# VectorE multiplies half of every fourth tile; ScalarE copies the other half of its g from PSUM and GpSimd multiplies it

## The chip, the cores and the metric

One NeuronCore of a Trainium2 chip. The metric is the device time in microseconds of one execution; a kernel's time is the median of its runs. In the profile PE is TensorE, DVE VectorE, ACT ScalarE, POOL GpSimd and SP the sync engine, which here only issues transfers.

## What is computed

One layer on x of 2 x 1024 tokens by 256 channels: layer norm, then the sum of x, a selective state space block (Mamba) and a mixture of 64 experts (128 inner units, 6 chosen for each token) with a shared expert. The part that the change touches is the state space recurrence over time, for 2 batches, 256 channels d and 64 states n:

```python
def step(h, inp):
    dt, b, xt, c = inp
    dA = jnp.exp(dt[:, :, None] * A)
    h = dA * h + dt[:, :, None] * b[:, None, :] * xt[:, :, None]
    y = jnp.einsum('bdn,bn->bd', h, c)
    return (h, y)
```

Below, dt is the step size and g = dt * xt, both rows over time for one batch and channel.

## The kernel before

A tile i holds two channels with their 64 states on the 128 partitions, and one batch's 1024 time steps along the free axis; 256 tiles make up the recurrence. Tiles run in 8 blocks of 32 (`body(it)`, it = 0 to 7, step s = 0 to 31; PRE = 1, so NPRE = 32; LATE = 231). For one tile:

- TensorE spreads the row dt of the two channels over the 128 partitions, into PSUM: `spread(0)` and `spread(1)` for the two halves of the time axis, from three bf16 parts of each value (PK) with a selection matrix (L1304). They go to banks 0/1 or 2/3 by the tile's parity (`bcast_dt`, two steps ahead, after scan i-2 is done, since that scan read the same banks).
- ScalarE makes exp(A dt) in place (`decay`, L834; semaphore `a_ready`).
- U = g * B is made in SBUF, a tile with four slots. Before the change, for tiles 32 to 230: tiles with i % 4 = 0 or 2 on GpSimd with rows of g fetched by DMA (X<-g_d); tiles with i % 4 = 1 on GpSimd from GS, which ScalarE copied in two halves from PSUM bank 5 (`bcast_ga`, L875); tiles with i % 4 = 3 (`half_g`) on VectorE from PSUM bank 4, in two halves (`bcast_g`, `product`, L1127): half 0 three tiles ahead, behind scan i-3, half 1 behind scan i-1. The remaining tiles (`two_g`) use banks 4 and 5 at once and one product of 1024 (L1122).
- VectorE runs the scan h = a h + U over 1024 steps (L1143), the result into H, which holds two groups of eight tiles.
- After eight tiles TensorE contracts H with C into PSUM bank 7 (`y_rows`, L1293), in three portions in the steps s % 8 = 1, 3 and 5 of the next group (YPART), and ScalarE copies it to YS (`evac_group`, L847) in step s % 8 = 5, behind the step's other work.

Beside it, in even steps from tile 36 on, pairs of expert slots are computed: TensorE's second layer of pair n-2 into bank 6 (L1390), first layer of pair n-1 into bank 4 (L1363), transposes of pair n into bank 6 (L1371); ScalarE copies the output to YO (L891), makes Relu and Square (L863, L867) and copies the transposes to XT (L870). The transposes wait for the YO copy, since both are in bank 6. Every eighth pair is left out (REST), so groups of eight tiles alternate between full ones and ones with a pair missing. There are 80 pairs.

Every engine takes its instructions strictly in the order of its program. In step s that order is, on TensorE: dt pair of tile s+2; g of VectorE's tile; in odd steps the copies' spread of g; the experts' matmuls (even s); y rows; in even steps the copies' spread. On ScalarE: exponential of tile s+2, experts' copies, copies of g, YS. On VectorE: scan s, product half 1 for tile s+1, product half 0 for tile s+3. GpSimd: product of tile s+4, which waits for scan s.

Of the kernel before, what the change touches and what calls it, by code (L numbers as in the profile page):

```python
# [17 lines left out]
P = 128  # L18
T = 2048
NBATCH = 2  # L20
# [41 lines left out]
def state_space_and_experts(nc, x, xprojT, dtT, vecs, A_l, outT, gateT, gbias, w_up, w_down, w_exp, out):  # L62
# [5 lines left out]
    with ctx:  # L68
        def sb(name, shape, dt=f32):
            return ctx.enter_context(nc.sbuf_tensor(name, shape, dt))  # L70
# [28 lines left out]
        U = sb("U", [P, 4, L])  # L99
        GS = sb("GS", [P, 2, L])  # L100
        PK = sb("PK", [P, NPK, 512], bf16)
        sel = sb("sel", [P, SUB, P], bf16)
# [177 lines left out]
        def by_gpsimd(it, c):  # L280

            if isinstance(it, int):
                return sum(not vector_tile(i) for i in range(it * SL + c))
            return (it - PRE) * (SL // 4 * 3) + c // 4 * 3 + min(c % 4, 3)

# [41 lines left out]
        def copy_step(i, k):  # L327

            return {(NPRE + 1, 0): 28, (NPRE + 1, 1): 29, (NPRE + 5, 0): 30}.get((i, k), i - 8 + 2 * k)

        def copies(it, s):

            n = it * SL + s if isinstance(it, int) else 3 * SL + s
            return [(k, i - n + s) for i in range(n, n + 10) for k in range(2)
                    if NPRE <= i < LATE and i % 4 == 1 and copy_step(i, k) == n]

# [244 lines left out]
        def _(pool):  # L581
# [46 lines left out]
            def body(it):  # L628
                for s in range(SL):
                    c = s + GLEAD  # L630
                    if not beyond(it, c) and on_gpsimd(it, c):
                        rows = gslot[dma_slot(c)] if g_rows_dma(it, c) else GS[:, act_slot(c), :]
                        if g_rows_dma(it, c):
                            pool.wait_ge(s_gs[dma_slot(c)], (by_dma(it, c) - dma_slot(c)) * 32 // NGS + 32)
                        else:
                            pool.wait_ge(g_copied, 2 * by_act(it, c) + 2)
                        pool.wait_ge(scan_done, it * SL + c - 3)
                        b = c // PAIRS % NBATCH
                        nc.gpsimd.tensor_tensor(U[:, c % 4, :], rows, B2[:, b * L:(b + 1) * L],  # L639
                                                ALU.mult).then_inc(u_pool, 1)  # L640
                    i = it * SL + c - NPRE
                    if 0 <= i < 4 * (DEFER // 3) and i % 4 != 2:
                        scatter(TT * TOPK - DEFER + i // 4 * 3 + min(i % 4, 2))
# [75 lines left out]
        def _(act):  # L719
# [129 lines left out]
            def body(it, moe):  # L849
                for s in range(SL):  # L850
# [20 lines left out]
                    for k, c in copies(it, s):  # L871
                        act.wait_ge(ga_bcast, 2 * by_act(it, c) + k + 1)
                        if k == 0 and not (isinstance(it, int) and it * SL + c - 8 < NPRE):
                            act.wait_ge(u_pool, by_gpsimd(it, c - 8) + 3)
                        nc.scalar.copy(GS[:, act_slot(c), 512 * k:512 * k + 512], ps[:, 5, :]).then_inc(g_copied, 1)  # L875
                    if it == BLK - 1 and s in (20, 21):
# [30 lines left out]
        def _(dve):  # L907
# [209 lines left out]
            def product(it, c, k):  # L1117

                b = c // PAIRS % NBATCH
                if two_g(it, c):  # L1120
                    dve.wait_ge(g_bcast, 2 * by_vector(it, c) + 2)
                    V.tensor_tensor(U[:, c % 4, :].rearrange("p (a c) -> p a c", a=2), ps[:, 4:6, :],  # L1122
                                    B2[:, b * L:(b + 1) * L].rearrange("p (a c) -> p a c", a=2), ALU.mult)\
                        .then_inc(g_used, 2)
                else:
                    dve.wait_ge(g_bcast, 2 * by_vector(it, c) + k + 1)
                    V.tensor_tensor(U[:, c % 4, 512 * k:512 * k + 512], ps[:, 4, :],  # L1127
                                    B2[:, b * L + 512 * k:b * L + 512 * k + 512], ALU.mult).then_inc(g_used, 1)

            def scan(it, s):  # L1130
                i = it * SL + s
                if isinstance(it, int) and i == GRP:
                    dve.wait_ge(parts_stored, 16 * 24)
                    dve.wait_ge(g_stored, 16 * 4)
                if s % GRP == 0:

                    dve.wait_ge(y_filled, at_least_0(it * 4 + s // GRP - 1))
                if on_gpsimd(it, s):
                    dve.wait_ge(u_pool, by_gpsimd(it, s) + 3)
                else:  # L1140
                    dve.wait_ge(g_used, 2 * by_vector(it, s) + 2)
                dve.wait_ge(a_ready, i + 1)
                V.tensor_tensor_scan(H[:, (s // GRP % 2) * GRP + s % GRP, :],  # L1143
                                     a_tile(s), U[:, s % 4, :], 0.0, ALU.mult, ALU.add).then_inc(scan_done, 1)

            def body(it, moe):
                for s in range(SL):
                    scan(it, s)
                    if not beyond(it, s + 1) and half_g(it, s + 1):
                        product(it, s + 1, 1)  # L1150
                    if not beyond(it, s + ULEAD) and not on_gpsimd(it, s + ULEAD):
                        product(it, s + ULEAD, 0)
# [34 lines left out]
        def _(pe):  # L1187
# [125 lines left out]
            def bcast_g(it, c, k):  # L1313
                v = by_vector(it, c)
                parts_for(it, c)
                if two_g(it, c):
                    pe.wait_ge(g_used, 2 * v)
                    if it * SL + c >= LATE:
                        pe.wait_ge(moe_relu, NPAIR)
                        pe.wait_ge(g_copied, 2 * by_act(BLK, 0))  # L1320
                    spread(2, c, 4)
                    spread(3, c, 5).then_inc(g_bcast, 2)
                else:
                    pe.wait_ge(g_used, 2 * v + k)
                    spread(2 + k, c, 4).then_inc(g_bcast, 1)

            def bcast_ga(it, c, k):
                a = by_act(it, c)
                parts_for(it, c)
                if isinstance(it, int) and it * SL + c == NPRE + 1:  # L1330
                    pe.wait_ge(g_used, 2 * NPRE)
                if k or not isinstance(a, int) or a:
                    pe.wait_ge(g_copied, 2 * a + k)
                spread(2 + k, c, 5).then_inc(ga_bcast, 1)

            def body(it, moe):
                for s in range(SL):
# [3 lines left out]
                    if not beyond(it, s + DLEAD):  # L1341
                        bcast_dt(it, s + DLEAD)
                    for k, c in ((1, s + 2), (0, s + GLEAD)):
                        if not beyond(it, c) and half_g(it, c):
# [5 lines left out]
                    if s % 2 == 1:  # L1350
                        for k, c in copies(it, s):
                            bcast_ga(it, c, k)
                    if done is not None:
                        second_layer(done, pairs_until(n - 1))
                    if middle is not None:

                        c = s + 3 - s % 4
                        pe.wait_ge(g_used, 2 * by_vector(it, c) + 1 + s % 4 // 2)
                        pe.wait_ge(moe_xT, middle + 1)
# [19 lines left out]
                    if it == 0 and s % 2 == 0 and SH_LAST + s // 2 < 2 * TT:  # L1379
                        shared_step(SH_LAST + s // 2)  # L1380
                    if s % 2 == 0:
                        for k, c in copies(it, s):
                            bcast_ga(it, c, k)

# [24 lines left out]
            pe.wait_ge(g_used, 2 * by_vector(BLK, 0))  # L1409
            pe.wait_ge(g_copied, 2 * by_act(BLK, 0))  # L1410
            pe.wait_ge(moe_out, NPAIR + 2)
# [49 lines left out]
```

## Time and profile before

| | us |
|---|---|
| median of 3 runs (lowest, highest) | 998.32 (996.9, 1007.28) |
| the profiled execution, its span | 1004.18, 1002.4 |
| busy VectorE / TensorE | 898.6 (90%) / 738.0 (74%) |
| busy GpSimd / ScalarE | 628.2 (63%) / 559.4 (56%) |

The first 184 us prepare (norm, projections, routing), then the 256 tiles run until 978.6 us, and from about 850 us on VectorE also sums the experts' outputs. Busy times are averages over these parts; the order of events in one group of eight tiles can only be read from the timelines. A matmul's record shows start and modelled end; starts are the safer measure.

### The profile page before, as it was taken

What the parts mean: (1) busy time and instruction counts of PE and PEld (TensorE: products, weight loads), DVE (VectorE), ACT (ScalarE), POOL (GpSimd) and SP (SyncE); (2) the same over time, 40 slices, a digit from 0 to 9 for tenths busy, and PEclk for the clock granted to TensorE, in tenths of its full rate; (3) what the DMA queues carried; (4) which work ended last, traced back from release to release, by engine and by line L of the source; (5) the groups of instructions that cost most, each with busy time, mean ns of one, the idle gap of its engine ahead of it and who ended that gap; (6) DMA issues with size and microseconds to landing.
All of it is one profiled execution on the core that took longest, in us unless ns stands there. A gap on an engine that the chain in (4) does not pass through costs nothing.

```text
span 1002.4 us, 18897 instructions
## 1 busy us (share of the span) xinstructions
PE 738.0 (74%) x6728; PEld 464.8 (46%) x6728; DVE 898.6 (90%) x758; ACT 559.4 (56%) x833; POOL 628.2 (63%) x412
## 2 busy tenths in 40 slices
PE   2947664585557989998798999989889985424338
PEld 2624343152125666655565665656655652112116
DVE  7689899889989999999899999999989999999994
ACT  3553125433336878777687877788777773212220
POOL 5161558877788656665666667666656667577760
PEclk9979797676577999999899999999999995555558
DMA  9659602535549999999999999999999965263332
GB/s 329 212 182 342 206 6 88 202 114 172 175 152 243 252 283 274 281 257 268 278 285 255 289 288 297 284 265 288 257 256 290 305 193 163 77 177 100 104 94 90
DMA packets 178206, 217.32 MB, mean 217 GB/s; under 512 B 50465, under 2 KB 137378, under 8 KB 177890
## 3 DMA queue, kind: packets, MB, share of 16 engines
q1 hardware_dynamic: 168898, 190.93, 67.4%
q0 software_dynamic: 9216, 25.18, 8.0%
q8 instruction: 56, 0.92, 0.4%
q14 instruction: 36, 0.29, 0.1%
HBM read 144.61 MB, written 71.30 MB: 215 GB/s over the span
## 4 chain that ended last, share of the span: by engine, by line
PE 45%; DVE 27%; issue 12%; ACT 7%; SPq 4%; DMA 3%; POOL 2%; DVEq 0%; ACTq 0%; POOLq 0%
PE ps L1293 18%; DVE H L1143 8%; PE ps L1304 6%; PE ps L1390 6%; PE ps L1363 5%; DVE U L1122 4%; DVE XN L1166 3%; ACT ps L834 3%; PE ps L1371 3%; DMA WE<-w_exp_dram 2%; PE ps L1406 1%; ACT YO L891 1%; DVE H L1048 1%; SPq L429 1%; PE ps L1243 1%
## 5 line engine op out<-in xcount | busy, mean ns | idle before, releaser
L1143 DVE TENSOR_TENSOR_SCAN H<-ps,U 128x1024 f32<-128x1024 f32 x256 | 581.6, 2283 | 38.0 <-ACT ps L834 31.9
L834 ACT ACTIVATE ps<-ps,Acur 128x1024 f32<-128x1024 f32 x256 | 278.9, 1090 | 243.4 <-PE ps L1304 242.0
L639 POOL TENSOR_TENSOR U<-X,B 128x1024 f32<-128x1024 f32 x100 | 238.0, 2380 | 166.5 <-DVE H L1143 107.3
L1304 PE MATMUL ps<-PK,sel 24*128 24x512 bf16 x824 | 154.9, 440 | 176.6 <-DVE H L1143 138.7
L1293 PE MATMUL ps<-H,CB 128*32 128x128 f32 x4096 | 240.9, 395 | 5.7 <-DVE H L1143 5.7
L1293 PEld LDWEIGHTS ps<-H,CB 128*32 128x32 f32 x4096 | 143.6, 130 | 85.5 <-issue 26.5
L1304 PEld LDWEIGHTS ps<-PK,sel 24*128 24x128 bf16 x824 | 43.0, 93 | 286.0 <-issue 278.6
L639 POOL TENSOR_TENSOR U<-GS,B 128x1024 f32<-128x1024 f32 x50 | 119.5, 2390 | 20.0 <-DVE H L1143 20.0
L713 POOL DMA_INDIRECT WE<-yg_d,slot x96 | 94.2, 981 | 40.9 <-issue 21.6
L625 POOL DMA_INDIRECT xg_d<-XN,slot x96 | 95.5, 995 | 35.5 <-issue 27.6
L1363 PE MATMUL ps<-XT,WE 128*128 128x128 f32 x640 | 94.7, 296 | 6.5 <-DMA WE<-w_exp_dram 6.5
L1363 PEld LDWEIGHTS ps<-XT,WE 128*128 128x128 f32 x640 | 90.9, 208 | 15.2 <-issue 11.4
L1390 PE MATMUL ps<-WE,AS 128*128 128x256 f32 x320 | 93.4, 415 | 0.0
L1122 DVE TENSOR_TENSOR U<-ps,B 128x1024 f32<-128x1024 f32 x57 | 68.6, 1204 | 14.9 <-PE ps L1304 14.9
L1127 DVE TENSOR_TENSOR U<-ps,B 128x512 f32<-128x512 f32 x98 | 65.3, 667 | 4.8 <-PE ps L1304 4.7
L1390 PEld LDWEIGHTS ps<-WE,AS 128*128 128x128 f32 x320 | 55.2, 192 | 22.5 <-issue 18.1
L1371 PE MATMUL ps<-ident,XG 128*128 128x128 f32 x320 | 53.8, 295 | 11.3 <-ACT YO L891 11.2
L875 ACT COPY GS<-ps 128x512 f32<-128x512 f32 x100 | 59.8, 598 | 0.1
L1166 DVE SCALAR_TENSOR_TENSOR XN<-WE,wn,XN 128x256 f32<-128x256 f32 x96 | 46.3, 482 | 8.0 <-DVE XN L1166 0.5
L870 ACT COPY XT<-ps 128x512 f32<-128x512 f32 x80 | 46.1, 577 | 9.7 <-PE ps L1371 8.9
L863 ACT ACTIVATE RL<-ps 128x256 f32<-128x256 f32 x80 | 31.0, 387 | 32.1 <-PE ps L1363 32.0
L891 ACT COPY YO<-ps 128x512 f32<-128x512 f32 x80 | 47.3, 591 | 2.7 <-PE ps L1390 2.6
(172 smaller groups left out, 661.2 us busy)
## 6 DMA issues: line engine op xcount, KB each, us to landing
X<-g_d SPq DMA_DIRECT2D x200, 256.0 KB, 5.9
WE<-w_exp_dram SPq DMA_DIRECT2D x160, 256.0 KB, 4.7
xg_d<-CB SPq DMA_DIRECT2D x20, 1024.0 KB, 10.9
XG<-xg_d SPq DMA_DIRECT2D x80, 256.0 KB, 6.3
yg_d<-YO SPq DMA_DIRECT2D x80, 256.0 KB, 6.0
PK<-pk_d SPq DMA_DIRECT2D x64, 128.0 KB, 5.6
pk_d<-H SPq DMA_DIRECT2D x12, 256.0 KB, 2.8
X<-x_dram SPq DMA_DIRECT2D x4, 512.0 KB, 5.7
```

The lines of the kernel that those rows point to most:

```text
L625: pool.indirect_dma_start(xg_d, bass.IndirectOffsetOnAxis(ap=slot[:, k, t:t + 1].bitcast(u32), axis=0), XN[:, t, :], None).then_inc(scatte ...
L639: nc.gpsimd.tensor_tensor(U[:, c % 4, :], rows, B2[:, b * L:(b + 1) * L], ALU.mult).then_inc(u_pool, 1)
L713: pool.indirect_dma_start(row(n), None, yg_d, bass.IndirectOffsetOnAxis(ap=slot[:, k, t:t + 1].bitcast(u32), axis=0))\
L834: nc.scalar.activation(a_tile(c), a_tile(c), ACT.Exp, scale=Acur[:, b, pair:pair + 1]).then_inc(a_ready, 1)
L1122: V.tensor_tensor(U[:, c % 4, :].rearrange("p (a c) -> p a c", a=2), ps[:, 4:6, :], B2[:, b * L:(b + 1) * L].rearrange("p (a c) -> p a c", ...
L1143: V.tensor_tensor_scan(H[:, (s // GRP % 2) * GRP + s % GRP, :], a_tile(s), U[:, s % 4, :], 0.0, ALU.mult, ALU.add).then_inc(scan_done, 1)
L1166: V.scalar_tensor_tensor(XN[:, t, :], row(n), wn[:, t, k:k + 1], XN[:, t, :], ALU.mult, ALU.add)\
L1293: ins = mm(o, CB[:, b, 16 * j + i, :], hb[:, :, :, 16 * j + i], start=(i == 0), stop=(i == 15))
L1304: return mm(ps[:, bank, :], sel[32 * g:32 * g + ROWS, c % SUB, :], PK[32 * g:32 * g + ROWS, c // SUB % NPK, :], start=True, stop=True)
L1363: ins = mm(ps[:, 4, u * P:(u + 1) * P], W1[:, middle % MBUF, u, k, :], XT[:, u, k, :], start=(k == 0), stop=(k == 1))
L1371: ins = nc.tensor.transpose(ps[:, 6, k * P:(k + 1) * P], XG[:, taken % MBUF, k // 2, k % 2 * P:(k % 2 + 1) * P], ident[:, :])
L1390: ins = mm(ps[:, 6, u * D:(u + 1) * D], AS[:, u, :], W2[:, p % MBUF, u, :], start=True, stop=True)
```

## The change

For tiles with i % 4 = 3 between 32 and 230 (49 of them) VectorE keeps only half 1 of the product. Half 0 goes the way of the tiles with i % 4 = 1: TensorE spreads it into bank 5, ScalarE copies it to a new tile GH, GpSimd multiplies it into U. The three copies for four tiles have a common order (`copied`): half 0 of tile i+2, half 0 of tile i (into GH), half 1 of tile i+2. In the steps with s % 4 = 1 there are now two, and the second one's spread stands at the end of TensorE's step, behind the y rows; in the steps with s % 4 = 3 there is one. The scan of these tiles waits for both VectorE's and GpSimd's half. The core of the diff:

```diff
+        GH = sb("GH", [P, 2, L // 2])
...
         def by_gpsimd(it, c):
-            if isinstance(it, int):
-                return sum(not vector_tile(i) for i in range(it * SL + c))
-            return (it - PRE) * (SL // 4 * 3) + c // 4 * 3 + min(c % 4, 3)
+            return sum(NPRE <= i < LATE for i in range(it * SL + c))
...
+        def copied(it, c, k):
+            i = it * SL + c
+            a = (i + (2 if i % 4 == 3 else 0) - NPRE) // 4
+            return 3 * a if i % 4 == 3 else max(3 * a - 1, 0) + (k if a == 0 else 2 * k)
...
         def copies(it, s):
...
+            found += [(0, i - it * SL) for i in range(n, n + 10)
+                      if NPRE <= i < LATE and i % 4 == 3 and max(i - 6, NPRE - 1) == n]
+            return sorted(found, key=lambda f: copied(it, f[1], f[0]))
...
+                    if not beyond(it, c) and half_g(it, c):
+                        pool.wait_ge(g_copied, copied(it, c, 0) + 1)
+                        pool.wait_ge(scan_done, it * SL + c - 3)
+                        b = c // PAIRS % NBATCH
+                        nc.gpsimd.tensor_tensor(U[:, c % 4, 0:512], GH[:, act_slot(c), :], B2[:, b * L:b * L + 512],
+                                                ALU.mult).then_inc(u_pool, 1)
...
                     for k, c in copies(it, s):
-                        act.wait_ge(ga_bcast, 2 * by_act(it, c) + k + 1)
+                        act.wait_ge(ga_bcast, copied(it, c, k) + 1)
...
-                        nc.scalar.copy(GS[:, act_slot(c), 512 * k:512 * k + 512], ps[:, 5, :]).then_inc(g_copied, 1)
+                        to = GS[:, act_slot(c), 512 * k:512 * k + 512] if on_gpsimd(it, c) else GH[:, act_slot(c), :]
+                        nc.scalar.copy(to, ps[:, 5, :]).then_inc(g_copied, 1)
...
-                    dve.wait_ge(g_bcast, 2 * by_vector(it, c) + k + 1)
-                    V.tensor_tensor(U[:, c % 4, 512 * k:512 * k + 512], ps[:, 4, :],
-                                    B2[:, b * L + 512 * k:b * L + 512 * k + 512], ALU.mult).then_inc(g_used, 1)
+                    dve.wait_ge(g_bcast, 2 * by_vector(it, c) + 2)
+                    V.tensor_tensor(U[:, c % 4, 512:1024], ps[:, 4, :],
+                                    B2[:, b * L + 512:b * L + 1024], ALU.mult).then_inc(g_used, 2)
...
-                if on_gpsimd(it, s):
+                if not two_g(it, s):
                     dve.wait_ge(u_pool, by_gpsimd(it, s) + 3)
-                else:
+                if not on_gpsimd(it, s):
                     dve.wait_ge(g_used, 2 * by_vector(it, s) + 2)
...
-                    if not beyond(it, s + ULEAD) and not on_gpsimd(it, s + ULEAD):
+                    if not beyond(it, s + ULEAD) and two_g(it, s + ULEAD):
                         product(it, s + ULEAD, 0)
...
-                    for k, c in ((1, s + 2), (0, s + GLEAD)):
+                    for k, c in ((1, s + 2),):
...
                     if s % 2 == 1:
-                        for k, c in copies(it, s):
+                        for k, c in copies(it, s)[:1]:
                             bcast_ga(it, c, k)
...
-                        pe.wait_ge(g_used, 2 * by_vector(it, c) + 1 + s % 4 // 2)
+                        pe.wait_ge(g_used, 2 * by_vector(it, c) + s % 4 // 2 * 2)
...
-                    if s % 2 == 0:
-                        for k, c in copies(it, s):
-                            bcast_ga(it, c, k)
+                    for k, c in copies(it, s)[s % 2:]:
+                        bcast_ga(it, c, k)
```

## Rows read from the trace of the kernel before

**Rows 1.** Windows: us, busy PE, PEld, DVE, ACT, POOL, granted clock, DMA share, GB/s
```profile
318.22:805.44 487.22, 440.50 (x4582) 295.39 (x4580) 450.06 (x266) 375.70 (x595) 315.04 (x133) 0.96 1.01 275
```

**Rows 2.** Groups by line, 318.22 to 805.44: busy, mean ns | idle before, releaser
```profile
L1143 DVE TENSOR_TENSOR_SCAN H<-ps,U 128x1024 f32<-128x1024 f32 x178 | 404.4, 2285 | 32.4 <-ACT ps L834 29.7
L639 POOL TENSOR_TENSOR U<-X,B 128x1024 f32<-128x1024 f32 x89 | 211.9, 2381 | 152.8 <-DVE H L1143 97.5 <-DMA X<-g_d 55.3
...
L639 POOL TENSOR_TENSOR U<-GS,B 128x1024 f32<-128x1024 f32 x44 | 105.1, 2390 | 18.8 <-DVE H L1143 18.8
...
L1127 DVE TENSOR_TENSOR U<-ps,B 128x512 f32<-128x512 f32 x88 | 58.7, 667 | 4.8 <-PE ps L1304 4.7
...
L875 ACT COPY GS<-ps 128x512 f32<-128x512 f32 x88 | 52.7, 599 | 0.0
```

**Rows 3.** Timeline of ScalarE, full group: start us, us, what [idle <-releaser]
```profile
550.29 1.09 ACT L834 ACTIVATE ps<-ps,Acur 128x1024 f32<-128x1024 f32 x1 [1.30 <-PE ps L1304]
551.35 0.59 ACT L891 COPY YO<-ps 128x512 f32<-128x512 f32 x1
...
559.96 0.60 ACT L875 COPY GS<-ps 128x512 f32<-128x512 f32 x1
561.00 0.27 ACT L847 COPY YS<-ps 128x128 f32<-128x128 f32 x1 [0.45 <-PE ps L1293]
561.37 1.09 ACT L834 ACTIVATE ps<-ps,Acur 128x1024 f32<-128x1024 f32 x1
...
565.46 0.60 ACT L875 COPY GS<-ps 128x512 f32<-128x512 f32 x1
565.94 1.10 ACT L834 ACTIVATE ps<-ps,Acur 128x1024 f32<-128x1024 f32 x1
```

**Rows 4.** Timeline of VectorE, same group
```profile
541.37 2.29 DVE L1143 TENSOR_TENSOR_SCAN H<-ps,U 128x1024 f32<-128x1024 f32 x1 [0.19 <-ACT ps L834]
543.57 0.67 DVE L1127 TENSOR_TENSOR U<-ps,B 128x512 f32<-128x512 f32 x1
544.15 4.46 DVE L1143 TENSOR_TENSOR_SCAN H<-ps,U 128x1024 f32<-128x1024 f32 x2
...
562.58 2.29 DVE L1143 TENSOR_TENSOR_SCAN H<-ps,U 128x1024 f32<-128x1024 f32 x1
```

**Rows 5.** Timeline of TensorE's matmuls, same group
```profile
549.86 0.39 PE L1304 MATMUL ps<-PK,sel 24*128 24x512 bf16 x2
550.18 1.13 PE L1390 MATMUL ps<-WE,AS 128*128 128x256 f32 x4
...
552.08 0.63 PE L1371 MATMUL ps<-ident,XG 128*128 128x128 f32 x4
552.64 0.51 PE L1304 MATMUL ps<-PK,sel 24*128 24x512 bf16 x4
553.08 2.36 PE L1293 MATMUL ps<-H,CB 128*32 128x128 f32 x40
...
560.88 0.39 PE L1304 MATMUL ps<-PK,sel 24*128 24x512 bf16 x2
...
565.02 0.39 PE L1304 MATMUL ps<-PK,sel 24*128 24x512 bf16 x2 [0.86 <-DVE H L1143]
```

**Rows 6.** Timeline of TensorE, next group, where a pair of experts is left out
```profile
573.78 0.39 PE L1304 MATMUL ps<-PK,sel 24*128 24x512 bf16 x2
574.32 0.47 PE L1304 MATMUL ps<-PK,sel 24*128 24x512 bf16 x2 [0.15 <-ACT RL L863]
574.72 2.36 PE L1293 MATMUL ps<-H,CB 128*32 128x128 f32 x40
```

**Rows 7.** Waits, 318.22 to 805.44: us in total, times, longest us
```profile
PE ps L1363 <- DMA WE<-w_exp_dram: 6.5, 3, 3.0
```

**Rows 8.** Windows of two full groups of eight tiles, columns as in Rows 1
```profile
584.05:606.62 22.57, 20.90 (x211) 14.51 (x210) 20.55 (x13) 17.55 (x29) 14.31 (x7) 0.92 1.07 285
...
671.78:693.00 21.22, 19.56 (x211) 13.36 (x210) 20.41 (x12) 17.41 (x29) 14.25 (x6) 1.00 1.05 293
```

More of the change, by code:

```diff
@@ L329, in copy_step @@
             return {(NPRE + 1, 0): 28, (NPRE + 1, 1): 29, (NPRE + 5, 0): 30}.get((i, k), i - 8 + 2 * k)
-        def copies(it, s):
-            n = it * SL + s if isinstance(it, int) else 3 * SL + s
-            return [(k, i - n + s) for i in range(n, n + 10) for k in range(2)
-                    if NPRE <= i < LATE and i % 4 == 1 and copy_step(i, k) == n]
+        def copied(it, c, k):
+            i = it * SL + c
+            a = (i + (2 if i % 4 == 3 else 0) - NPRE) // 4
+            return 3 * a if i % 4 == 3 else max(3 * a - 1, 0) + (k if a == 0 else 2 * k)
+        COPIED = 3 * ((LATE - 1 - NPRE) // 4 + 1) - 1
+        def copies(it, s):
+            n = it * SL + s
+            found = [(k, i - it * SL) for i in range(n, n + 10) for k in range(2)
+                     if NPRE <= i < LATE and i % 4 == 1 and copy_step(i, k) == n]
+            found += [(0, i - it * SL) for i in range(n, n + 10)
+                      if NPRE <= i < LATE and i % 4 == 3 and max(i - 6, NPRE - 1) == n]
+            return sorted(found, key=lambda f: copied(it, f[1], f[0]))
         def beyond(it, c):
@@ L635, in body @@
                         else:
-                            pool.wait_ge(g_copied, 2 * by_act(it, c) + 2)
+                            pool.wait_ge(g_copied, copied(it, c, 1) + 1)
                         pool.wait_ge(scan_done, it * SL + c - 3)
@@ L1319, in bcast_g @@
                         pe.wait_ge(moe_relu, NPAIR)
-                        pe.wait_ge(g_copied, 2 * by_act(BLK, 0))
+                        pe.wait_ge(g_copied, COPIED)
                     spread(2, c, 4)
@@ L1323, in bcast_g @@
                 else:
-                    pe.wait_ge(g_used, 2 * v + k)
-                    spread(2 + k, c, 4).then_inc(g_bcast, 1)
+                    pe.wait_ge(g_used, 2 * v)
+                    spread(3, c, 4).then_inc(g_bcast, 2)
             def bcast_ga(it, c, k):
-                a = by_act(it, c)
                 parts_for(it, c)
-                if isinstance(it, int) and it * SL + c == NPRE + 1:
+                if it * SL + c == NPRE + 1:
                     pe.wait_ge(g_used, 2 * NPRE)
-                if k or not isinstance(a, int) or a:
-                    pe.wait_ge(g_copied, 2 * a + k)
+                if copied(it, c, k):
+                    pe.wait_ge(g_copied, copied(it, c, k))
                 spread(2 + k, c, 5).then_inc(ga_bcast, 1)
@@ L1409, in _ @@
             pe.wait_ge(g_used, 2 * by_vector(BLK, 0))
-            pe.wait_ge(g_copied, 2 * by_act(BLK, 0))
+            pe.wait_ge(g_copied, COPIED)
             pe.wait_ge(moe_out, NPAIR + 2)
```

## The prediction

> **What bounds the kernel now.** I read the sums first, then the schedule. The stretch that counts runs from the scan of tile 40 (318.22 us) to that of tile 216 (805.44 us): 22 groups of eight tiles with the experts' work beside them [rows 1]. VectorE is busy for 450 of its 487 us, TensorE for 440, ScalarE for 376, GpSimd for 315. VectorE looks like the bound, and the change takes work from it. But two of the others are nearly as full, and the groups by line show that the scans' idle time of 32.4 us ends almost wholly (29.7) on ScalarE's exponentials at L834 [rows 2]. So the order inside one group has to be read.
>
> The timelines of an undisturbed group, from the scan at 541.37 to that at 562.58 (tile 8 of the next group, 21.2 us), give it. Call the steps s0 to s7; step s of TensorE spreads dt for tile s+2 when scan s is done, in even steps adds the experts' matmuls, in s1, s3 and s5 the y rows. ScalarE in step s exponentiates tile s+2 and then, in its order, does the experts' copies, the copies of g, and in s5 the copy YS of the y rows. Look at the last link [rows 3]: TensorE begins s6 at 560.88, right behind the y rows and without a wait. ScalarE copies YS at 561.00, exponentiates at 561.37, and scan 8 starts at 562.58 [rows 4], 0.12 us behind the exponential's end (561.37 + 1.09). TensorE's next s0 at 565.02 waited for that scan (0.86 us idle) [rows 5]. The chain is thus TensorE s1 to s6, exponential of tile 8, scan 8, TensorE s0. VectorE's own product at 543.57 is on it nowhere: it delays scan 1 from 543.57 to 544.15 [rows 4], and by scan 8 that is forgotten. The same holds between s1 and s3: experts' output copy YO at 551.35 releases the transposes at 552.08, and they the spreads at 552.64 [rows 3, 5].
>
> **What is removed.** 49 half products of 667 ns [rows 2] leave VectorE. The pitch is less than the duration: 544.15 - 543.57 = 0.58 us each [rows 4], so 28 us of VectorE's time. They stood behind scans s0 and s4. In the 22 groups the chain above does not pass through them, and I count nothing for 44 of them. The cover is the exponential that each next scan waits for; were it gone, they would be worth 25 us (first rival). The five outside the stretch, before 318 and after 805 us, where little or no experts' work runs, I count in full: 5 x 0.58 = -2.9 us. Between nothing and that is the bound.
>
> **GpSimd.** A full product lasts 2390 ns [rows 2]; a half lies between half of it (1.2 us) and the whole. 44 x 1.2 = 53 us on an engine with 172 us idle in this stretch [rows 1]. It may begin when scan c-4 is done and must be done before scan c, three scans and a product later: at 2285 ns a scan [rows 2] some 7 us for at most 4.8 us of work in its queue. No cost.
>
> **The moved spread.** The number of spreads stays. Before, s1 and s3 issued four at once. Now s1 and s5 issue four, then the y rows, then one more (tile s+6, bank 5) at the end of the step; s3 and s7 issue three. Four take 553.08 - 552.64 = 0.44 us, two 550.18 - 549.86 = 0.32 us [rows 5], so one more among others is 0.06. Behind the y rows the extra spread is followed at once by the dt pair of the next step: I take 0.06, bounds 0 and 0.32 (what a pair costs). Its wait for the bank is covered: in s5 the copy that frees it runs from 559.96 to 560.56 [rows 3], the spread comes at 560.88 [rows 5]; with less than 0.3 us to spare.
> The Trainium skill (TensorE: Matmul & The Clock Gate, Part 3 on row/col tiling) says that matmuls on different row groups run side by side and that a weight load overlaps those in flight only where the row groups differ. That fits four spreads costing hardly more than two, and speaks against a lone one behind the full-height y rows; whether it would share with the next pair no row shows. If not, the upper bound holds, which is the third rival.
>
> **The new copy on ScalarE.** This is where I see the price. 49 copies of 599 ns [rows 2] are added, and each waits for that late spread, so it cannot begin until the y rows are over. It is in ScalarE's queue ahead of the YS copy and of the next exponential. A spread pair that begins at 549.86 lets its exponential start at 550.29, 0.43 us later [rows 3, 5]; I give the single spread the same (bounds 0.12, as YS at 561.00 follows 560.88, and 0.43). From a copy to the next exponential is 565.94 - 565.46 = 0.48 us when ready [rows 3] (upper bound the full 0.60). YS then adds 0.15 (its 0.27 less the 0.12 by which the other copy's pitch is under its duration).
> - At s5, each group: exponential of tile 8 at 560.88 + 0.43 + 0.48 + 0.15 = 561.94 instead of 561.37: +0.57, and with it scan 8 and TensorE's s0. Bounds +0.26 and +0.81.
> - At s1: exponential of tile 4 at 549.86 + 0.43 + 0.48 = 550.77 instead of 550.29: +0.48. YO and, since the transposes at 552.08 come 0.73 behind YO's start, the transposes and all of TensorE behind them move by 0.48. Bounds +0.17 and +0.60. In every second group a pair of experts is left out; there s2 has no transposes, and the delay ends in ScalarE's slack.
> - In those groups the change also gives something. At 573.78 the dt pair went out, but the spread of g (bank 4) waited for ScalarE's Relu until 574.32 and the y rows began at 574.72 [rows 6]: 0.94 us. Without that spread it is three at once, 0.38 us: -0.56.
>
> Sum for a full group: 0.57 + 0.48 + 2 x 0.06 (late spreads) - 0.06 (three instead of four in s3) = +1.11. For a group with the pair left out: 0.57 + 0.12 - 0.56 = +0.13. There are 11 of each: 11 x 1.24 = +13.6 us. With the edges, -2.9: **+10.7 us**. DMA traffic is unchanged, and the queue of SP waits for the same tiles' products as before.
>
> Against the profiled execution's 1004.18 us (span 1002.4) that is 1014.9. The median of the runs is 998.32, 0.6% lower; 1.1% of that added gives **1009 us**. By the bounds the 11 pairs of groups cost from 11 x (0.52 + 0.17 - 0.62) = +0.8 to 11 x (1.62 + 0.60 + 1.28 - 0.62) = +31.7 us, so -2.1 to +28.8 us in all.
>
> **Rivals.**
> 1. VectorE is the pace after all (faster). If the exponentials come before the scans ask, because the late copy fits into ScalarE's idle time, the 44 products give their 0.58 each: 25.5 + 2.9 = 28 us, 970 us; as TensorE idles only 0.86 us at s0 of such a group [rows 5] against 1.16 of saving, about 985 is more likely. For it: VectorE's 92% busy. Against it: scan 8 at 562.58 starts on its exponential, and that on TensorE. It decides only if the exponential of tile 8 comes no later than now, that is if the copy is out of its way.
> 2. Loads absorb it (no change). GpSimd's rows of g arrived late for 55.3 us [rows 2], the experts' weights for 6.5 us in three waits, the longest 3.0 [rows 7], with the DMA share at 1.01 [rows 1]. A slower rhythm gives loads more time. If the waits for weights go, and no others come, +10.7 becomes +4 or +5: 1003 us.
> 3. TensorE pays more. The late spread at 0.32 instead of 0.06 costs 4 x 0.26 x 11 = 11 us more: 1020. Or the granted clock: the group from 584.05 took 22.57 us at a mean of 0.92, its twin from 671.78 took 21.22 at 1.00 [rows 8]; TensorE's matmuls of s0 ran at 1.2 instead of 2.4 GHz there, after an idle stretch waiting for a scan. Eight of the eleven full groups look like the first. Scans that come later lengthen that idle stretch; if the other three fell too, +4 us.
>
> **How the numbers follow.** Forecast 0.50, around 1009 (1003 to 1015 by itself), rival 1 0.12, rival 2 0.22, rival 3 0.16. More than 1% (about what a measurement of this kernel can tell from no change) is under 988 or over 1008. The forecast lies on that edge: somewhat over half of it is slower by over 1%, all of rival 3 too, and rival 2 and the rest are within 1%. That makes faster 0.12, same 0.40, slower 0.48. The range goes from 990, which leaves out most of rival 1, to 1021.
>
> **What would show it.** In the changed profile: 49 copies of 128x512 more at L875's successor, ended by TensorE with idle time before them; the wait of ScalarE's exponentials for TensorE smaller; VectorE's busy time down by about 33 us, but its scans' idle time before ScalarE's exponentials up by more (from 29.7 to 60 or so); exponential and scan of tile 8 starting 1.1 and 2.3 us after the y rows' end instead of 0.5 and 1.7; groups of eight at 22.2 to 22.4 (full) and 21.5. I am wrong if groups of eight fall under 21 us, if scans start back to back behind s4, or if ScalarE's copy runs during the y rows.

## The result and the profile after

The changed kernel takes 1010.96 us (median of 15 runs, 1008.34 to 1015.86) against 998.32 us before, also the median of 15; the ratio is 1.0121, 95% interval 1.0100 to 1.0141. It is slower, by just over 1%. The profiled execution took 1013.54 us, its span is 1011.7 us. The prediction was 1009 us.

First the windows (us; busy PE, PEld, DVE, ACT, POOL; granted clock, DMA share, GB/s): the stretch that [rows 1] shows, then a full group, one with a pair left out, a full group at a lower mean clock, and one with a pair left out at a lower mean clock.

```profile
318.17:816.45 498.28, 439.16 (x4579) 294.20 (x4579) 425.03 (x221) 392.50 (x639) 369.52 (x178) 0.95 1.00 268
451.20:473.37 22.17, 19.42 (x209) 13.41 (x209) 19.27 (x10) 18.17 (x31) 16.75 (x9) 1.00 1.07 281
519.33:540.61 21.28, 18.86 (x208) 12.09 (x207) 19.21 (x11) 17.39 (x29) 16.74 (x9) 1.00 0.94 251
540.61:564.08 23.47, 20.73 (x209) 14.36 (x209) 19.38 (x11) 18.38 (x31) 16.72 (x9) 0.93 1.08 291
473.37:496.03 22.66, 20.39 (x208) 13.43 (x207) 19.32 (x10) 17.42 (x29) 16.70 (x9) 0.92 1.04 295
```

Before, a full group is the second of [rows 8]; the window of one with a pair left out was:

```profile
693.00:714.33 21.33, 19.20 (x210) 12.51 (x208) 20.40 (x12) 16.61 (x27) 13.48 (x6) 1.00 1.02 274
```

From tile 40 to tile 216 it is 498.28 us instead of 487.22, +11.1; tiles 32 to 39 and 216 to 231 gave back 2.1, and with 0.3 in the rest that is the +9.3 us between the two profiled spans. The medians are 12.6 us apart. VectorE has 25 us less to do and is busy for 425 us only. A full group at full clock takes 22.17 us where it took 21.22, one with a pair left out 21.28 where it took 21.33: 0.90 us more for the two together, so 9.9 of the 11.1 us for the 11 pairs of groups. The remaining 1.2 us are in what groups take beyond these lengths, at a lower clock or waiting for weights.

The groups by line of the same stretch, the answer to [rows 2] (busy, mean ns | idle before, releaser):

```profile
L1160 DVE TENSOR_TENSOR_SCAN H<-ps,U 128x1024 f32<-128x1024 f32 x177 | 400.2, 2285 | 68.1 <-ACT ps L850 64.1 <-POOL U L655 1.0 <-POOL U L645 0.6
...
L850 ACT ACTIVATE ps<-ps,Acur 128x1024 f32<-128x1024 f32 x176 | 192.6, 1094 | 18.8 <-PE ps L1321 18.8
...
L645 POOL TENSOR_TENSOR U<-GH,B 128x512 f32<-128x512 f32 x45 | 57.1, 1269 | 25.2 <-DVE H L1160 18.4 <-ACT GH L892 6.9
...
L1144 DVE TENSOR_TENSOR U<-ps,B 128x512 f32<-128x512 f32 x44 | 29.7, 675 | 5.3 <-PE ps L1321 5.1
L892 ACT COPY GH<-ps 128x512 f32<-128x512 f32 x44 | 25.8, 586 | 48.5 <-PE ps L1321 48.5
```

VectorE's 44 half products are gone; its scans' idle time before ScalarE's exponentials went from 29.7 to 64.1 us, more than the 25 us that were taken away. Before the change ScalarE's exponentials waited for TensorE like this (us in total, times, longest us):

```profile
ACT ps L834 <- PE ps L1304: 54.0, 55, 1.5
```

This wait did not shrink but moved: now 48.5 us of it stand before the GH copy and 18.8 before the exponential.

The link that sets a group's length, in the full group from 451.20: ScalarE, then TensorE's matmuls, then the scan of tile 8 (the answers to [rows 3], [rows 5] and [rows 4]).

```profile
460.08 0.59 ACT L892 COPY GH<-ps 128x512 f32<-128x512 f32 x1 [1.25 <-PE ps L1321]
460.56 1.10 ACT L850 ACTIVATE ps<-ps,Acur 128x1024 f32<-128x1024 f32 x1
461.57 0.60 ACT L908 COPY YO<-ps 128x512 f32<-128x512 f32 x1
...
471.50 0.59 ACT L892 COPY GH<-ps 128x512 f32<-128x512 f32 x1 [0.81 <-PE ps L1321]
471.98 0.27 ACT L863 COPY YS<-ps 128x128 f32<-128x128 f32 x1
472.13 1.11 ACT L850 ACTIVATE ps<-ps,Acur 128x1024 f32<-128x1024 f32 x1
```

```profile
453.64 0.39 PE L1321 MATMUL ps<-PK,sel 24*128 24x512 bf16 x2 [2.50 <-DVE H L1160]
...
459.66 0.39 PE L1321 MATMUL ps<-PK,sel 24*128 24x512 bf16 x3
459.98 1.13 PE L1405 MATMUL ps<-WE,AS 128*128 128x256 f32 x4
...
462.31 0.63 PE L1387 MATMUL ps<-ident,XG 128*128 128x128 f32 x4 [0.31 <-ACT YO L908]
...
471.07 0.39 PE L1321 MATMUL ps<-PK,sel 24*128 24x512 bf16 x3
471.39 1.13 PE L1405 MATMUL ps<-WE,AS 128*128 128x256 f32 x4
```

```profile
473.37 2.29 DVE L1160 TENSOR_TENSOR_SCAN H<-ps,U 128x1024 f32<-128x1024 f32 x1 [0.79 <-ACT ps L850]
```

The late spread and the dt pair go out together at 471.07. The GH copy starts 0.43 us later, YS 0.48 behind it, the exponential of tile 8 another 0.15 on, at 1.06 us after the spread; before it was 0.49 (561.37 - 560.88). The scan follows 1.24 us after the exponential's start. In s1 it is the same without YS: 459.66, 460.08, 460.56, then YO at 461.57, and TensorE's transposes at 462.31 waited 0.31 us for it.

### The profile page after: what moved, and what is told of

Its sections match the earlier page's. It is cut to its first block and busy times, and to the rows that moved or that the text cites. A ratio compares the mean times of both kernels' runs of the same rounds, so it can differ in the third digit from the quotient of the medians.

```text
span 1011.7 us, 19137 instructions
## 1 busy us (share of the span) xinstructions
PE 732.9 (72%) x6727; PEld 463.2 (46%) x6728; DVE 870.6 (86%) x709; ACT 578.2 (57%) x882; POOL 688.7 (68%) x461
## 5 line engine op out<-in xcount | busy, mean ns | idle before, releaser
L1321 PE MATMUL ps<-PK,sel 24*128 24x512 bf16 x824 | 145.1, 434 | 185.3 <-DVE H L1160 148.1
L1321 PEld LDWEIGHTS ps<-PK,sel 24*128 24x128 bf16 x824 | 38.3, 93 | 287.9 <-issue 284.9
L645 POOL TENSOR_TENSOR U<-GH,B 128x512 f32<-128x512 f32 x49 | 62.2, 1269 | 25.6 <-DVE H L1160 18.7
L892 ACT COPY GH<-ps 128x512 f32<-128x512 f32 x49 | 28.7, 587 | 54.4 <-PE ps L1321 54.4
L886 ACT COPY XT<-ps 128x512 f32<-128x512 f32 x80 | 46.4, 580 | 10.7 <-PE ps L1387 8.9
L1387 PEld LDWEIGHTS ps<-ident,XG 128*128 128x128 f32 x320 | 39.0, 152 | 26.6 <-issue 26.1
```

What stands on the lines that cost most here:

```text
L892: nc.scalar.copy(to, ps[:, 5, :]).then_inc(g_copied, 1)
L1321: return mm(ps[:, bank, :], sel[32 * g:32 * g + ROWS, c % SUB, :], PK[32 * g:32 * g + ROWS, c // SUB % NPK, :], start=True, stop=True)
L1387: ins = nc.tensor.transpose(ps[:, 6, k * P:(k + 1) * P], XG[:, taken % MBUF, k // 2, k % 2 * P:(k % 2 + 1) * P], ident[:, :])
```

## The experiments

Four kernels ran on one chip, then four, then two, each time beside the kernel before, whose median was 1001.25, 999.97 and 999.16 us there. So each is compared by its ratio to that kernel; the changed kernel itself (1.0121) was timed beside the kernel before on another occasion. e8 has four runs, the others 8 to 12. "Group" is the length of an undisturbed group of eight tiles, full / with a pair left out (- where the profiled execution has none). The kernel before has 21.22 / 21.33 us, the changed one 22.17 / 21.28.

| kernel | median us | ratio to before, 95% interval | group us |
|---|---|---|---|
| e1, changed, GH copy of 8 columns | 998.07 | 0.9951 (0.9910 to 0.9992) | 21.33 / 20.88 |
| e2, before, half product of 8 columns | 999.98 | 0.9982 (0.9946 to 1.0017) | 21.11 / 21.33 |
| e3, changed, GpSimd's half of 8 columns | 1011.32 | 1.0099 (1.0068 to 1.0130) | - / 21.28 |
| e4, changed, GH copies behind | 1002.37 | 1.0019 (0.9981 to 1.0058) | 21.22 / 21.52 |
| e5, before, filled | 992.68 | 0.9926 (0.9893 to 0.9958) | 21.23 / 21.33 |
| e6, changed, filled | 1000.65 | 1.0011 (0.9970 to 1.0052) | 22.17 / 21.28 |
| e7, changed, only s5 behind | 1000.69 | 1.0010 (0.9981 to 1.0040) | 21.72 / 20.95 |
| e8, changed, only s1 behind | 1010.27 | 1.0103 (1.0054 to 1.0153) | 21.79 / 21.69 |
| e9, e7 filled | 992.16 | 0.9910 (0.9875 to 0.9944) | 21.65 / 20.96 |
| e10, before, filled in half the groups | 995.24 | 0.9946 (0.9917 to 0.9975) | 21.23 / 21.34 |

**e1: the copy made short, its wait kept.** GH is zeroed once at the start, and most of half 0 of every fourth tile is left out.

```diff
-                        nc.scalar.copy(to, ps[:, 5, :]).then_inc(g_copied, 1)
+                        if on_gpsimd(it, c):
+                            nc.scalar.copy(to, ps[:, 5, :]).then_inc(g_copied, 1)
+                        else:
+                            nc.scalar.copy(to[:, 0:8], ps[:, 5, 0:8]).then_inc(g_copied, 1)
```

> The changed kernel, but ScalarE's copy into GH takes 8 columns instead of 512 (GH is zeroed once at the start; so half 0 of every fourth tile is left out of the result). The copy keeps its place in ScalarE's queue and its wait for the late spread. Theory (the 0.48 us that the copy holds back the next exponential is the price): the exponential of tile 8 comes 0.63 instead of 1.06 us after the late spread's start, that of tile 4 0.5 instead of 0.9; a full group of eight tiles takes 21.3 us, one with a pair left out 20.9, and the kernel 990 to 998 us, a little under the kernel before. Rival (the wait for the late spread itself, or the extra half on GpSimd, is the price): 1006 to 1011 us. Rival (VectorE is the pace): the same as the changed kernel.

Its ScalarE timeline in a full group at both places, then the windows of the stretch and of the two kinds of group:

```profile
680.43 0.17 ACT L896 COPY GH<-ps 128x8 f32<-128x8 f32 x1 [1.25 <-PE ps L1325]
680.49 1.10 ACT L851 ACTIVATE ps<-ps,Acur 128x1024 f32<-128x1024 f32 x1
...
691.42 0.17 ACT L896 COPY GH<-ps 128x8 f32<-128x8 f32 x1 [0.81 <-PE ps L1325]
691.49 0.27 ACT L864 COPY YS<-ps 128x128 f32<-128x128 f32 x1
691.65 1.10 ACT L851 ACTIVATE ps<-ps,Acur 128x1024 f32<-128x1024 f32 x1
```

```profile
317.75:802.78 485.03, 435.30 (x4586) 290.42 (x4585) 425.50 (x221) 374.06 (x639) 369.15 (x178) 0.97 1.02 276
671.55:692.88 21.33, 19.25 (x211) 13.27 (x211) 19.24 (x10) 17.30 (x31) 16.69 (x9) 1.00 1.04 286
692.88:713.76 20.88, 18.92 (x212) 12.26 (x210) 19.30 (x10) 16.67 (x29) 16.28 (x8) 1.00 0.99 290
```

The exponential follows the copy's start by 0.06 us instead of 0.48 in s1 and by 0.23 instead of 0.63 in s5, with the same wait in front. The groups are as forecast to 0.03 us. So it is the time that the copy takes in ScalarE's queue, not the wait for the late spread, nor GpSimd, which still does its half here. The median of 998.07 us is at the edge of the expectation (990 to 998). That range was reckoned from a kernel before of 998.32 us, and here it took 1001.25; 0.9951 of 998.32 is 993.4 us.

**e2: what the change removes, all but 8 columns, with nothing in its place.**

```diff
-                    V.tensor_tensor(U[:, c % 4, 512 * k:512 * k + 512], ps[:, 4, :],
-                                    B2[:, b * L + 512 * k:b * L + 512 * k + 512], ALU.mult).then_inc(g_used, 1)
+                    w = 512 if k else 8
+                    V.tensor_tensor(U[:, c % 4, 512 * k:512 * k + w], ps[:, 4, 0:w],
+                                    B2[:, b * L + 512 * k:b * L + 512 * k + w], ALU.mult).then_inc(g_used, 1)
```

> The kernel before, but VectorE's product for half 0 of every fourth tile takes 8 columns instead of 512 (that half of U keeps old values, which is left out of the result); spreads, waits and queues stay. It is what the change removes, with nothing put in its place. Theory (those 0.58 us each are hidden behind the exponential that the scans wait for): only the products outside the experts' stretch count, 995 to 998 us. Rival (VectorE is the pace): 49 x 0.5 = 25 us less, 973 us; half of it 985 us.

```profile
317.10:799.91 482.81, 439.91 (x4576) 295.49 (x4576) 428.61 (x266) 374.65 (x594) 315.20 (x133) 0.96 1.04 277
581.31:602.42 21.11, 19.45 (x211) 13.37 (x210) 19.41 (x12) 17.39 (x29) 14.22 (x6) 1.00 1.07 301
644.95:666.28 21.33, 19.21 (x210) 12.52 (x208) 19.45 (x12) 16.58 (x27) 13.96 (x6) 1.00 0.98 277
```

VectorE is busy for 429 us instead of 450 in the stretch, and the groups are 21.11 and 21.33 us: 0.1 us less and the same. The median of 999.98 us is 2 us over the expected range, but beside a kernel before of 1001.25: the 21 us taken from the busiest engine bought no time that the runs can tell from none. The rival with VectorE as the pace falls.

**e3: GpSimd's half made short.** Here too GH is zeroed once, and most of half 0 of these tiles is left out.

```diff
-                        nc.gpsimd.tensor_tensor(U[:, c % 4, 0:512], GH[:, act_slot(c), :], B2[:, b * L:b * L + 512],
+                        nc.gpsimd.tensor_tensor(U[:, c % 4, 0:8], GH[:, act_slot(c), 0:8], B2[:, b * L:b * L + 8],
...
```

> The changed kernel, but GpSimd's half product takes 8 columns instead of 512 (left out of the result); its waits stay. Theory (GpSimd is ready long before the scan needs it, and does not slow VectorE): 1009 to 1012 us, the same as the changed kernel. Rival (GpSimd's 1.27 us is late for the scan, or its reads of SBUF hold VectorE up): 1000 us or less, and shorter scans.

```profile
L1161 DVE TENSOR_TENSOR_SCAN H<-ps,U 128x1024 f32<-128x1024 f32 x176 | 397.9, 2285 | 64.8 <-ACT ps L851 61.4 <-POOL U L646 0.9 <-issue 0.5
...
L646 POOL TENSOR_TENSOR U<-GH,B 128x8 f32<-128x8 f32 x45 | 9.2, 204 | 31.8 <-DVE H L1161 24.4 <-ACT GH L893 7.1 <-issue 0.2
```

GpSimd's half lasts 204 ns instead of 1269, and neither the time nor the scan's 2285 ns moves. GpSimd's part costs nothing.

**e4, e7 and e8: the whole work, the copy at another place.** In e4 every GH copy is made in the step after, behind the exponential and YO and before the Relu; in e7 only that of s5, in e8 only that of s1.

```diff
                     if done is not None:
                         outputs(done)
+                    p_it, p_s = (it, s - 1) if s else (it - 1, SL - 1)
+                    for k, c in (copies(p_it, p_s) if p_it >= 0 and s % 2 == 0 else []):     # e7: p_s % 8 == 5; e8: p_s % 8 == 1
+                        if half_g(p_it, c) and p_it * SL + c > NPRE + 3:
+                            act.wait_ge(ga_bcast, copied(p_it, c, k) + 1)
+                            act.wait_ge(u_pool, by_gpsimd(p_it, c - 8) + 3)
+                            nc.scalar.copy(GH[:, act_slot(c), :], ps[:, 5, :]).then_inc(g_copied, 1)
...
                     for k, c in copies(it, s):
+                        if half_g(it, c) and it * SL + c > NPRE + 3:     # e7: and s % 8 == 5; e8: and s % 8 == 1
+                            continue
```

> The changed kernel with all its work, but ScalarE makes the GH copy one step later: behind the next exponential and the experts' output copy YO, before the Relu. Theory (place in ScalarE's queue is the price): exponentials of tiles 4 and 8 start 0.43 and 0.49 us after the spread again; the copy falls into the 0.30 us in which ScalarE waited for the Relu's input; full groups 21.2 us, the others 21.3 (there TensorE's spread in s3 now waits for the copy, which takes back the 0.56); 994 to 1000 us. Rival (the extra work on ScalarE costs wherever it stands): 1006 to 1011 us.

> The changed kernel with ScalarE's GH copy moved behind the next exponential and YO only where it is spread in s5; the one of s1 stays in front. Theory (the delay of tile 8's exponential costs 0.57 us in every group, full or not): full groups 22.17 - 0.57 = 21.6 us, the others 21.28 - 0.57 = 20.7 us, 11 x 1.14 = 12.5 us less than the changed kernel, 996 to 1001 us. Rival (scan 8 is held by something else, TensorE or VectorE): 1008 us or more.

> The changed kernel with the GH copy moved behind only where it is spread in s1. Theory (there it costs 0.48 us in full groups by way of YO and the transposes, nothing in the others, where moving it makes TensorE's s3 spread wait for the copy and takes the 0.56 back): full groups 21.7 us, the others 21.8 us, about the same as the changed kernel, 1008 to 1013 us. Rival (the delay costs the same in s1 as in s5): 998 to 1002 us.

The windows of e4, e7 (stretch, full, pair left out) and e8 (pair left out, full):

```profile
317.29:809.38 492.09, 441.80 (x4580) 290.89 (x4578) 426.15 (x221) 390.82 (x638) 371.31 (x177) 0.97 1.01 272
722.43:743.65 21.22, 19.68 (x212) 13.12 (x210) 19.28 (x11) 18.04 (x31) 16.81 (x8) 1.00 1.07 292
743.65:765.17 21.52, 19.31 (x210) 12.44 (x208) 19.38 (x11) 17.35 (x29) 16.82 (x8) 1.00 1.03 280
```

```profile
317.48:807.42 489.94, 441.36 (x4583) 292.49 (x4582) 425.47 (x221) 391.13 (x639) 370.03 (x177) 0.96 1.01 273
543.08:564.80 21.72, 19.87 (x212) 13.15 (x210) 19.38 (x10) 18.12 (x31) 16.80 (x8) 1.00 1.07 290
564.80:585.75 20.95, 18.79 (x210) 12.37 (x208) 19.21 (x10) 17.32 (x29) 16.44 (x8) 1.00 1.00 277
```

```profile
611.11:632.80 21.69, 19.23 (x208) 12.15 (x207) 19.38 (x10) 17.41 (x29) 16.83 (x9) 1.00 0.93 259
724.01:745.79 21.78, 19.35 (x209) 13.46 (x209) 19.16 (x10) 18.07 (x31) 16.78 (x9) 1.00 1.08 263
```

With the same work on every engine, e4 is about 10 us faster than the changed kernel and e7 11 us (1.0019 and 1.0010 against 1.0121); e8, at 1.0103, can't be told from it. By the undisturbed groups of the table, 11 pairs of them give back 7.8, 8.6 and -0.3 us. So most of the price is the copy's place in s5, which every group pays; in s1 full groups pay it and the others don't, and moving it there costs the others (21.69 instead of 21.28 us) what it gives the full ones (21.79 instead of 22.17). Moving it in s5 gives back 0.45 us in a full group and 0.33 in the others, not the whole 0.57. e4's median of 1002.37 us missed its range (up to 1000), e7's 1000.69 came to the end of its own (up to 1001), while their groups are within 0.25 us of the expectation. A lower clock is not what the profiles show there: the traces of e1, e4 and e7 hold 9 records of a fall to 1.2 GHz each in the stretch, the kernel before 10. In e4's profiled execution TensorE waited 12.4 us for weights, where it was 6.5 before [rows 7], and the kernel before was itself 3 us slower beside e4 than the value that its range was reckoned from.

**e5, e6, e10: the clock.** Transposes whose result nobody reads fill TensorE's wait for scan 8.

```diff
+                    if moe and s % GRP == GRP - 1:        # e10: only where a pair is left out
+                        pe.wait_ge(y_evac, it * 4 + s // GRP)
+                        for _ in range(5 if (it * 4 + s // GRP) % 2 else 10):      # e6: 5 and 12
+                            nc.tensor.transpose(ps[:, 7, 256:384], ident[:, :], ident[:, :])
```

> The kernel before with matmuls added that nobody reads: at the end of TensorE's step s7 of each group with experts' work 5 transposes (full groups) or 10 (a pair left out) of 128x128 into an unused part of bank 7, in the time in which TensorE waits for scan 8 (0.86 and 1.66 us). Nothing else changes. Theory (the groups that take 22.4 instead of 21.3 us do so because the granted clock falls to 1.2 GHz after that idle stretch): the stretches at 1.2 GHz between 318 and 806 us, 11 in the kernel before, go to 3 or fewer, 986 to 992 us. Rival (the clock falls for another reason, or the slow groups come from late transfers): no fewer of them, 998 to 1001 us.

> The changed kernel with the same filling (5 and 12 transposes). Theory: undisturbed groups stay at 22.17 and 21.28 us, the stretches at 1.2 GHz nearly vanish, 998 to 1003 us, so about 12 us over the kernel before with its filling: the change costs the same with a steady clock. Rival (part of the change's price is the clock): the distance to the kernel before with filling is under 8 us.

> The kernel before with the 10 filling transposes only in s7 of the groups with a pair left out (where TensorE then waits 1.66 us for the scan), none in the full ones (0.86 us). Theory (the clock falls after the longer idle stretch): as good as filling both, no or next to no stretch at 1.2 GHz between 318 and 806 us, 990 to 995 us. Rival (any of the two idle stretches lets it fall): half of the 11 stretches stay, 996 to 998 us.

Windows of e5 (stretch, a full group), e6 (stretch, full, pair left out) and e10 (stretch), and from e10's waits the one for the experts' weights (us, times, longest us):

```profile
318.83:787.89 469.06, 449.30 (x4749) 302.49 (x4747) 449.07 (x266) 374.00 (x595) 314.73 (x133) 1.00 1.05 285
660.22:681.45 21.23, 20.81 (x221) 14.43 (x220) 20.42 (x13) 17.40 (x29) 14.26 (x6) 1.00 1.07 296
```

```profile
317.32:799.37 482.05, 447.20 (x4767) 301.59 (x4768) 423.65 (x220) 391.36 (x639) 370.37 (x178) 1.00 1.03 278
668.86:691.03 22.17, 20.82 (x221) 14.65 (x221) 19.27 (x10) 18.18 (x31) 16.75 (x9) 1.00 1.06 285
691.03:712.31 21.28, 19.62 (x214) 12.75 (x214) 19.21 (x10) 17.39 (x29) 16.73 (x9) 1.00 1.05 293
```

```profile
317.57:802.18 484.61, 448.06 (x4691) 300.66 (x4688) 449.82 (x265) 374.88 (x595) 315.17 (x133) 0.98 1.03 276
```

```profile
PE ps L1363 <- DMA WE<-w_exp_dram: 13.2, 11, 2.5
```

In e5's profiled execution the stretch ran at 2.4 GHz but for its first microsecond, in 469.1 us instead of 487.2, and the groups kept their length: only the long ones are gone. That execution was the fastest of e5's ten (985.59 us), the kernel before's was above its median, and part of these 18 us is weights that came late before, [rows 7], and hardly in e5. By medians the gain is 7 us. The other executions had the higher clock too: the mean over a whole execution was 0.846 to 0.858 in e5, with a median of 0.840 in the kernel before beside it.

In e6 likewise, with one fall left, beside a wait for weights. The changed kernel and the kernel before, both filled, are 8 us apart (ratio 1.0011 over 0.9926, 1.0086), where they were 12.6 apart. I had expected about 12, the rival under 8: the measurement stands at the rival's bound, and it agrees with the groups, 11 x 0.90 - 2.1 = 7.8 us. But resampling the runs gives a 95% interval of 3 to 15 us for these 8, and of about -3 to +10 us for the 4.7 by which the two distances differ. So by their times alone the runs can't tell whether the change costs anything by way of the clock.

The profiles lean that way. Between tiles 40 and 216 the records of the granted clock show 13 falls to 1.2 GHz in the changed kernel, and 13 in e3 and e8, which keep the copy ahead of tile 8's exponential at full length; 10 in the kernel before (the expectations of e5 and e10 say 11) and in e2, 9 in e1, e4 and e7. Three more falls at about 1.35 us each (22.57 against 21.22 us, [rows 8]) would be 4 us, an estimate.

What comes before a fall differs as well. In the kernel before, seven of the ten come right behind the 1.66 us in which TensorE waits for scan 8 in s0 of a full group, one behind a wait of 1.28 us there, and two beside waits for weights. In e10, where only these longer gaps are filled, no full group ran at a lower clock; the four falls that were left stand in groups that waited for the experts' weights, 13.2 us in 11 waits against 6.5 in three before [rows 7]. So in the kernel before the longer idle stretch is the one that matters most (e2, which hardly differs from it, has one fall behind 0.95 us). e10's median of 995.24 us lies between the ranges of theory and rival, and the times don't tell it from e5. In the changed kernel that stretch is 2.50 us, and seven of the 13 falls come behind it and two beside waits for weights; but four come behind the shorter one of 0.96 us, as here, in the group from 473.37 that took 22.66 us:

```profile
475.81 0.44 PE L1321 MATMUL ps<-PK,sel 24*128 24x512 bf16 x2 [0.96 <-DVE H L1160]
```

Nor does an idle stretch always bring a fall: the 2.50 us before 453.64 did not. No experiment here separates what decides it.

**e9: the change mended and filled** (e7 with 5 and 10 transposes).

> The changed kernel with the GH copy of s5 moved behind the next exponential and with the filling transposes (5 and 10): all that was learnt put on the change. Theory: undisturbed full groups 21.7 us, the others 20.95, a pair 42.7 us, 0.1 over the kernel before; outside the experts' stretch 2 us less; no stretch at 1.2 GHz; so the same as the kernel before with its filling, 990 to 995 us. Rival (work taken from VectorE is worth something once the rest is out of the way): 985 us or less.

```profile
317.28:798.07 480.79, 449.26 (x4748) 299.84 (x4747) 424.78 (x221) 390.16 (x639) 369.23 (x177) 1.00 1.02 278
670.11:691.76 21.65, 21.04 (x222) 14.28 (x220) 19.38 (x11) 18.11 (x31) 17.67 (x9) 1.00 1.06 285
```

992.16 us, with e5's 992.68 the best here; both beat both kernels, and they can't be told apart. The groups are as expected, and the rival's 985 us or less did not come. Even mended, the change brings nothing that the runs can show.

## Why the prediction was right, point by point

The chain and the copy's price were right; the spreads were mis-sized, and that the sum came so near the result is in part luck.

- **The chain.** "TensorE s1 to s6, exponential of tile 8, scan 8, TensorE s0" is what the profile after shows, and e2 confirms that VectorE's half product was off it. Counting nothing for 44 of 49 was right (0.1 us a full group in e2). As a sign the prediction gave "VectorE's busy time down by about 33 us", which is 49 whole durations; its own pitch of 0.58 for the 44 in the stretch gives 25.5, and 25.0 was measured.
- **The copy.** The steps 0.43, 0.48 and 0.15 were measured as 0.43, 0.48 and 0.15; +0.57 at s5 and +0.47 at s1 (460.56 - 459.66, less 0.43). e1 (the copy short) and e4 and e7 (the copy elsewhere) show them as causes, e8 shows that s1 counts in full groups only.
- **GpSimd.** No cost, as said; the half took 1269 ns, near the lower bound of 1.2 us.
- **Spreads: the mis-sized term.** I took 0.44 us for four and 0.32 for two from [rows 5] and so 0.06 for one more. But the 0.44 held a wait for the Relu: of those four the third starts only at 552.68, and the Relu before it, whose bank it takes, ran from 552.24 to 552.62. The timeline of TensorE after, with a pair left out, has three and four spreads in 0.32 us (530.62 - 530.30, 536.01 - 535.69), and with the late one it is also 0.32 (471.39 - 471.07):

```profile
530.30 0.39 PE L1321 MATMUL ps<-PK,sel 24*128 24x512 bf16 x3
530.62 2.36 PE L1310 MATMUL ps<-H,CB 128*32 128x128 f32 x40
...
535.69 0.39 PE L1321 MATMUL ps<-PK,sel 24*128 24x512 bf16 x4
536.01 2.36 PE L1310 MATMUL ps<-H,CB 128*32 128x128 f32 x40
```

The late spread costs 0, not 0.06; three in s3 save 0.44 - 0.32 = 0.12 in a full group and 0.94 - 0.32 = 0.62 in the others [rows 6]. With that the sums are 0.57 + 0.48 - 0.12 = +0.93 (measured +0.95) and 0.57 - 0.62 = -0.05 (measured -0.05). (Four spreads that do wait for the Relu still take longer, 0.51 us from 456.42 to 456.93.) In the stretch that is 11 x 0.88 = 9.7 us where I had 13.6; the groups measured 9.9. (So the signs named for a group, 22.2 to 22.4 us full and 21.5 with a pair left out, came out a little high against 22.17 and 21.28.) The third rival's 0.32 for a lone spread did not happen, since the dt pair came right with it, 0.32 us for all three. The Trainium skill's rule on different row groups (TensorE: Matmul & The Clock Gate, Part 3) did not settle between the two; the trace agrees with the part of it by which they run side by side, the three starting within 0.01 us.
- **The edges.** -2.1 instead of -2.9. After tile 216 three products gave 1.8 us, as counted; tiles 32 to 39 gave 0.3 instead of 1.2, since the scan of tile 36 already waits longer for its exponential than before (0.81 us, at 308.41, against 0.41 at 308.15).
- **The clock.** I took nothing for it in the sum and had it in the third rival at +4, by way of the three full groups that had not fallen. TensorE's idle stretch before s0 did grow, from 1.66 to 2.50 us (row 453.64), and the stretch has three falls more; but full groups at the lower clock were 7, where they had been 8, and the new ones are groups with a pair left out. About 4 us is the estimate; the times of e5 and e6 don't exclude that it is nothing.
- **The sum.** From profiled execution to profiled execution it was +10.7 forecast and +9.3 measured. The spreads were 3.7 us too high, the edges 0.8 us too favourable; not counted were the 1.2 us of groups beyond their undisturbed length (clock and loads together, since weights were waited for 1.7 us less) and 0.3 in the rest. So 1009 came out near 1011 partly because errors of both signs cancelled, and the medians ended up 12.6 us apart, not 9.3, while the 15 executions of either kernel range over 7.5 and 11.5 us.
- **Loads.** The second rival did not show in the time. Weights were waited for about as long as before (4.8 against 6.5 us). GpSimd's wait for its rows of g did fall, from 55.3 to 31.1 us, as a slower rhythm would have it, but it is not on the chain. No experiment changed the loads, so these runs can't exclude that they take part in the scatter of single runs (985 to 1000 us for e5).

What stays open: what makes single runs of one kernel differ by 1%, what decides whether an idle stretch brings a fall of the clock, and the clock's exact share.

## What to carry to other kernels

Before taking work from the busiest engine, follow one period of the loop link by link: if its next instruction starts on another engine's release, the time taken away turns into waiting (29.7 to 64.1 us here). On an engine with strict order, a new instruction costs by where it stands: one that waits for a late producer, put ahead of an instruction on the path, costs its full pitch (0.48 us here) each time, though that engine is busy only four fifths of the time. And where TensorE must wait anyway, look at what its clock does afterwards: five or ten useless transposes in the gap gained 7 us, while moving the work gained nothing.

## What the runs showed of the hardware that was not expected

- A group that runs at 1.2 GHz for a part takes about 1.35 us more (22.57 against 21.22 us). Such falls followed idle stretches of TensorE of only 1.66 us, in the changed kernel also of 0.96 us; filling the gap kept the clock at 2.4 GHz through 469 us. The Trainium skill (TensorE: Matmul & The Clock Gate, Part 1, HAM oscillation) describes such falls after waits for transfers, in its example of about 3 to 5 us. The trace agrees in kind, with a wait for VectorE's scan in its place, and shows them after shorter waits.
- Two, three and four spreads of 24 rows and 512 columns all take 0.32 us from the first's start to the next work, where none of them waits.
- A 128x8 copy on ScalarE lasted 0.17 us and let the next instruction start after 0.06; a 128x512 copy 0.59 and 0.48. A 128x8 product on GpSimd took 204 ns, one of 128x512 1269, one of 128x1024 2386.
